# Shared expert of a mixture layer in parts of 128 hidden units, and token ranks from two products

## Chip, cores and metric

The kernel runs on one NeuronCore of a Trainium2 chip. The metric is device time in microseconds (us) of one execution of the whole program. A NeuronCore has TensorE (matrix products, with weight loads as separate instructions), VectorE, ScalarE, GpSimd (called POOL in the profile) and SyncE (SP, which here issues nearly all direct transfers). Each runs its own queue of instructions in order; semaphores order the engines among each other.

## The reference

A small language model tower in float32: token embeddings, one attention layer, and one mixture-of-experts layer, each of the last two behind a layer norm. Only the mixture layer matters here. It takes 4096 tokens (16 batches of 256) with 256 features, 8 experts of which each token uses 4, and one shared expert that every token uses. The hidden size is 682.

```python
def _swiglu(u, w1, w2, w3):
    h = jnp.einsum('...d,hd->...h', u, w1)
    v = jnp.einsum('...d,hd->...h', u, w2)
    return jnp.einsum('...h,dh->...d', jax.nn.sigmoid(h) * h * v, w3)
gate = jnp.einsum('bsd,ed->bse', x, Wg) + routing_bias
_, top_idx = jax.lax.top_k(gate, K)
mask = jax.nn.one_hot(top_idx, E, dtype=gate.dtype).sum(-2)
probs = jax.nn.softmax(jnp.where(mask > 0, gate, -jnp.inf), axis=-1)
weights = probs * mask
out = _swiglu(x, Ws1, Ws2, Ws3)          # the shared expert
# plus, for each routed expert, its _swiglu times the token's weight
```

## The kernel before

The program has four stages, one after the other: embedding and projections, attention, `route_and_share`, and `experts`. The change lies in `route_and_share` alone. Constants: `P` = 128 partitions, `T` = 256 tokens a batch, `NA` = 2 halves of a batch, `KC` = 2 halves of the 256 features, `NE` = 8 experts, `TOPK` = 4, `HF` = 682 hidden units, cut for both stages into `NHT` = 6 parts of `HT` = 114 units (684, the last two are padding).

`route_and_share` loops over the 16 batches. In a pass it computes for batch `it` the gate, the four experts of each token with their weights, each token's slot in its expert's list, and the shared expert; and it normalises and transposes batch `it + 1`. The loop of each engine is written out by hand, and the order within each is fixed.

- SP (L1620 to L1627): stores the normalised rows `xn` (L1620), loads the next batch into `h2s` (named h2in in the profile, L1622), loads a share of the routed experts' weights (L1623, L1624), waits for `summed`, loads `hres` (L1626) and stores `acc` (L1627). Ahead of the loop it loads small constants, the shared weights `W12s` (two transfers, L1608) and `W3s` (one, L1609), `hres`, and clears the slot table (L1613).
- TensorE: gate product `pR` (L1694); the up product `pU` (L1700), for each of 6 parts two factors times two feature halves, that is 24 products with weights of 128 rows by 114 columns, moving 256 tokens; the transposes of `xn` (L1674); the ranks `pP` (L1708 to L1712), five products with a 128 by 128 triangle (`before`) or all ones (`ones4`) and the choice mask `top` (topmask in the profile); then the down product `pD` (L1717), 12 products of 114 rows, six for each half of the batch. A float32 product is two weight loads and two product instructions in the trace, so 24 products are 48 instructions.
- ScalarE: the silu of each part (`sl`, L1929). After the second part it loads another table, takes the root for the next layer norm (L1911, L1914) and the exponentials of the gate (L1934), and loads the silu table back (L80). After the sixth part it copies the transposed rows (L1919).
- VectorE: `choose` (L1796 to L1812), `hidden_of(0)` (each is one `gT` at L1788, silu times the second factor), the statistics of the next batch (L1728 to L1735), `hidden_of(1)`, `order_of` (L1831 to L1837), `hidden_of(2)`, `xn` of the next batch (L1743), `hidden_of(3)`, `weigh` (L1817 to L1823), `hidden_of(4)`, `hidden_of(5)`, `place` (L1843 to L1861: slots, addresses and pairs), and at last `acc` (L1878), which adds `hres` and raises `summed`.
- POOL: with the addresses written, eight scatters of pairs into the slot table (L1661). Ahead of the loop it sets constants (L1636 to L1645) and seeds the table (L1651).

TensorE waits with a part t of the up product for `gT` of part t - 3 (four buffers in `pU`), with the transposes for `xn` of the next batch, with the ranks for the choice, and with the down product for all six `gT`. Behind the loop VectorE works out a table of tiles (L1892 to L1905), then the stage `experts` begins (its SP transfers at L1989).

Of the kernel before, what the change touches and what calls it, by code (L numbers as in the profile page):

```python
# [1506 lines left out]
def route_and_share(nc, sems, loaded, consts, h2_d, w12, w3, wg, bias, token_ids, firsts, pads, lists, W12, W3, w_in, carry, tile, expert, xn_d, out_rows, slot_d):  # L1507
# [5 lines left out]
    with ExitStack() as ctx:  # L1513
# [4 lines left out]
        def sig(name, per=1):  # L1518
            signals.append(Signal(nc, sems, "p4_" + name, per))
            return signals[-1]  # L1520

        W12s = sb("W12s", [P, KC, 2, NHT * HT])
        W3s = sb("W3s", [HT, NHT, D])
        wg_s = sb("wg_s", [P, KC, NE])
        bias_s = sb("bias_s", [P, NE])
        toks = sb("toks", [P, NT])
# [31 lines left out]
        pair = sb("pair", [P, NA, TOPK, 2])  # L1558
        pad = sb("pad", [P, 2 * NE * NTE])
        back, seed_f = sb("back", [P, 1]), sb("seed_f", [P, 4, NE])  # L1560
        seed_at = sb("seed_at", [P, NE], I32)
        sl = sb("sl", [HT, 3, T])
        gT = sb("gT", [HT, NHT, T])
        acc = sb("acc", [P, NA, D])
        zero4, step4, step_s = sb("zero4", [P, 1]), sb("step4", [P, 1]), sb("step_s", [P, 1])

# [14 lines left out]
        pD = ps("pD", [P, NA, D])  # L1581
        pX = ps("pX4", [P, KC, T])
        pR = ps("pR", [P, NA, NE])
        pP = ps("pP", [P, NA + 1, NE])

        table = sig("table")
        cleared, moved, carried, shared_in = sig("cleared"), sig("moved"), sig("carried"), sig("shared_in")
        h2_in, res_in, mean, root, normed = sig("h2_in", 16), sig("res_in", 16), sig("mean", 5), sig("root", 2), sig("normed", NA)
        xn_out, xt_p, xt, gate, gexp = sig("xn_out", 16), sig("xt_p"), sig("xt"), sig("gate"), sig("gexp")
        router, chosen, place_p, placed, pairs = sig("router", 12), sig("chosen"), sig("place_p"), sig("placed", 14), sig("pairs", 3)  # L1590
        told = sig("told")
        seed, seed_p, seeded = sig("seed"), sig("seed_p"), Signal(nc, sems, "p4_seeded", 16, first=0)
        padded = sig("padded")
# [7 lines left out]
        @block.sync  # L1601
        def _(sp):
            sp.dma_start(h2s[:], rows_of(h2_d, 0)).then_inc(h2_in.sem, 16)
            for dst, src in ((wg_s[:], wg.rearrange("(c p) n -> p c n", p=P)), (bias_s[:], bias.partition_broadcast(P)),
                             (toks[:], token_ids), (carry[:], firsts.partition_broadcast(P)), (pad[:], pads), *zip((tiles[:], nth[:], upto5[:].rearrange("p i j -> p (i j)"), first[:]), lists)):
                sp.dma_start(dst, src).then_inc(loaded.sem, 16)
            for c in range(KC):
                sp.dma_start(W12s[:, c].rearrange("p m n -> p (m n)"), w12[:, 0, c * 2 * NHT * HT:(c + 1) * 2 * NHT * HT]).then_inc(shared_in.sem, 16)  # L1608
            sp.dma_start(W3s[:].rearrange("p t n -> p (t n)"), w3[:, 0, :]).then_inc(shared_in.sem, 16)  # L1609
            sp.dma_start(hres[:], rows_of(h2_d, 0)).then_inc(res_in.sem, 16)  # L1610

            sp.wait_ge(padded.sem, padded.count(1))
            sp.dma_start(slot_d.rearrange("(p n) m -> p (n m)", p=P), pad[:]).then_inc(cleared.sem, 16)  # L1613

            up_share, down_share = NE * KC // B, NE * NHT // B
            w12_parts, w3_parts = w12.rearrange("p e (c n) -> p (e c) n", c=KC), w3.rearrange("p e (t n) -> p (e t) n", t=NHT)
            W12_parts, W3_parts = W12[:].rearrange("p e c m n -> p (e c) (m n)"), W3[:].rearrange("p e t n -> p (e t) n")
            with sp.Fori(0, B) as it:
                wait(sp, it, normed, NA)
                sp.dma_start(rows_of(xn_d, it), xn[:]).then_inc(xn_out.sem, 16)  # L1620

                sp.dma_start(h2s[:], rows_of(h2_d, (it + 1) % B)).then_inc(h2_in.sem, 16)  # L1622
                sp.dma_start(W12_parts[:, DS(it * up_share, up_share)], w12_parts[:, DS(it * up_share + KC, up_share)]).then_inc(w_in.sem, 16)  # L1623
                sp.dma_start(W3_parts[:, DS(it * down_share, down_share)], w3_parts[:, DS(it * down_share + NHT, down_share)]).then_inc(w_in.sem, 16)  # L1624
                wait(sp, it, summed, 1)
                sp.dma_start(hres[:], rows_of(h2_d, (it + 1) % B)).then_inc(res_in.sem, 16)  # L1626
                sp.dma_start(rows_of(out_rows, it), acc[:]).then_inc(stored.sem, 16)  # L1627
            sp.wait_ge(cleared.sem, cleared.count(16))
            sp.wait_ge(xn_out.sem, xn_out.count(16 * B))
            sp.wait_ge(stored.sem, stored.count(16 * B))  # L1630
            sp.wait_ge(res_in.sem, res_in.count(16 * (B + 1)))

        @block.gpsimd
        def _(pool):
            start(pool, signals + [w_in])
            pool.memset(zero4[:], 0.0).then_inc(consts.sem, 1)  # L1636
            pool.memset(ident4[:], 0.0).then_inc(consts.sem, 1)
            pool.memset(lower[:], 1.0).then_inc(consts.sem, 1)
# [13 lines left out]
                                        in_=pad[:, 0:2], in_offset=None).then_inc(seeded.sem, 16)  # L1652
            pool.wait_ge(seeded.sem, seeded.count(16 * NE))
            with pool.Fori(0, B) as it:
                wait(pool, it, placed, 14)
# [12 lines left out]
        def _(pe):  # L1668
# [16 lines left out]
            pe.wait_ge(seed.sem, seed.count(8))  # L1685
            mm(pP[:, 0, :], before[:], top[:, 0, :], start=True, stop=True).then_inc(seed_p.sem, 1)
            pe.wait_ge(seed.sem, seed.count(11))
            pe.wait_ge(shared_in.sem, shared_in.count(16 * 3))
            with pe.Fori(0, B) as it:
                wait(pe, it, xt, 1)  # L1690
                wait(pe, it, router, 0)
# [3 lines left out]
                last.then_inc(gate.sem, 1)  # L1695
                for t in range(NHT):
                    wait(pe, it, hidden, max(0, t - 3))
                    for m in range(2):
                        for c in range(KC):
                            last = mm(pU[0:HT, t % 4, m, :], W12s[:, c, m, t * HT:(t + 1) * HT], xT[:, c, :],  # L1700
                                      start=(c == 0), stop=(c == KC - 1))
                    last.then_inc(up.sem, 1)

# [1 line left out]
                transposes()  # L1705
                wait(pe, it, chosen, 1)
                wait(pe, it, placed, 0)
                mm(pP[:, 0, :], before[:], top[:, 0, :], start=True, stop=True)  # L1708
                mm(pP[:, 1, :], ones4[:], top[:, 0, :], start=True, stop=False)
                mm(pP[:, 1, :], before[:], top[:, 1, :], start=False, stop=True)  # L1710
                mm(pP[:, 2, :], ones4[:], top[:, 0, :], start=True, stop=False)
                mm(pP[:, 2, :], ones4[:], top[:, 1, :], start=False, stop=True).then_inc(place_p.sem, 1)  # L1712
                wait(pe, it, hidden, NHT)
                wait(pe, it, summed, 0)
                for a in range(NA):
                    for t in range(NHT):
                        last = mm(pD[:, a, :], gT[:, t, a * P:(a + 1) * P], W3s[:, t, :], start=(t == 0), stop=(t == NHT - 1))  # L1717
                last.then_inc(down.sem, 1)

        @block.vector  # L1720
        def _(dve):
# [62 lines left out]
            with dve.Fori(0, B) as it:  # L1784
                def hidden_of(t):
                    wait(dve, it, silu, t + 1)
                    wait(dve, it, down, 0)
                    dve.tensor_tensor(gT[:, t, :], sl[:, t % 3, :], pU[0:HT, t % 4, 1, :], ALU.mult).then_inc(hidden.sem, 1)  # L1788

                def chained(n):  # L1790
                    wait(dve, it, router, n)
# [48 lines left out]
                def place():  # L1840

                    wait(dve, it, place_p, 1)
                    dve.tensor_tensor(slot[:], pP[:, 0:NA, :], carry[:, None, :].broadcast_to([P, NA, NE]), ALU.add).then_inc(placed.sem, 1)  # L1843
                    step(7)
                    dve.tensor_tensor(carry[:], pP[:, NA, :], carry[:], ALU.add).then_inc(placed.sem, 1)
                    dve.tensor_tensor(hs[:], hot[:], slot[:].unsqueeze(2).broadcast_to([P, NA, TOPK, NE]), ALU.mult).then_inc(placed.sem, 1)
                    step(9)
                    dve.reduce_sum(slotf[:], hs[:], X).then_inc(placed.sem, 1)
                    step(10)
                    dve.tensor_copy(sloti[:], slotf[:]).then_inc(placed.sem, 1)  # L1850
                    step(11)
# [3 lines left out]
                    step(13)  # L1855
# [52 lines left out]
        def _(act):  # L1908
# [16 lines left out]
            with act.Fori(0, B) as it:  # L1925
                for t in range(NHT):
                    wait(act, it, up, t + 1)
                    wait(act, it, hidden, max(0, t - 2))
                    act.activation(sl[:, t % 3, :], pU[0:HT, t % 4, 0, :], ACT.Silu).then_inc(silu.sem, 1)  # L1929
                    if t == 1:  # L1930
                        load_table(act, False)
                        root_of(it + 1)
# [321 lines left out]
```

## Time and profile before

| what | us |
|---|---|
| median of three runs | 2867.01 |
| their lowest and highest | 2852.48 and 2870.17 |
| the profiled execution | 2850.47 |
| its span in the profile | 2848.7 |

| engine | busy us | share of the span |
|---|---|---|
| TensorE products | 2493.6 | 88% |
| TensorE weight loads | 1970.1 | 69% |
| VectorE | 1367.0 | 48% |
| GpSimd | 1190.5 | 42% |
| ScalarE | 874.3 | 31% |

All times in rows are microseconds from the span's start unless marked ns. An engine is busy while an instruction of it runs; weight loads (PEld) overlap products (PE). The end of a product is modelled, so successive products overlap in the rows. The routing loop runs from about 1412 to 1720 us, the routed experts from there to the end.

### The profile page before, as it was taken

The numbers are of one execution on the slowest core, as the hardware profiler recorded it, in microseconds if no ns is written. First come the engines' busy times: TensorE is split into PE (matmuls) and PEld (weight loads), VectorE is DVE, ScalarE is ACT, GpSimd is POOL, SyncE is SP. The second block draws the span as 40 slices with busy tenths as digits, with TensorE's granted clock in tenths as the row PEclk, the third lists the DMA queues.
The fourth block names the chain that finished last, engine by engine and source line by source line (L and its number), as shares of the span: only waits on it lengthen the run. The fifth ranks groups of instructions, "written<-read, shape, count | busy, mean of one in ns | idle before, by whom it ended". The sixth has DMA issues, their size and how long they took to land. (4 is left out here: it accounts for less than half of the span.)

```text
span 2848.7 us, 83601 instructions
## 1 busy us (share of the span) xinstructions
PE 2493.6 (88%) x28916; PEld 1970.1 (69%) x28917; DVE 1367.0 (48%) x3827; ACT 874.3 (31%) x2092; POOL 1190.5 (42%) x1217
## 2 busy tenths in 40 slices
PE   5878762888889888888599997999999999999997
PEld 3655542777777677777488885777777777777775
DVE  3567557667667667667455553222222222222222
ACT  2455440334434344444222321222212222212221
POOL 4455442544445455445243443333333333333333
PEclk9899885999999999999799998999999999999999
DMA  2343347455455545545433331122122122112111
GB/s 50 103 124 116 99 112 138 95 109 114 105 102 109 118 98 116 117 96 116 120 107 101 118 118 30 32 33 33 31 33 33 31 33 33 31 33 33 31 33 28
DMA packets 435246, 221.54 MB, mean 78 GB/s; under 512 B 285116, under 2 KB 417425, under 8 KB 432995
## 3 DMA queue, kind: packets, MB, share of 16 engines
q1 hardware_dynamic: 399202, 175.89, 25.0%
q0 software_dynamic: 35840, 42.44, 9.6%
q8 instruction: 188, 3.08, 0.5%
q14 instruction: 16, 0.12, 0.0%
HBM read 134.75 MB, written 83.50 MB: 77 GB/s over the span
## 5 line engine op out<-in xcount | busy, mean ns | idle before, releaser
L2065 PE MATMUL pD<-W,hT 114*128 x1620 | 374.7, 381 | 6.2 <-DVE hT L2124 6.2
L2065 PEld LDWEIGHTS pD<-W,hT 114*128 114x128 f32 x1620 | 309.1, 191 | 68.4 <-issue 6.5
L2048 PE MATMUL pH<-W,xT 128*128 x1080 | 334.5, 452 | 1.3 <-ACT xT L2151 1.3
L2048 PE MATMUL pV<-W,xT 128*128 x1080 | 332.1, 450 | 0.0
L1448 ACT ACTIVATE Ps<-pS,nm 128x224 f32<-128x224 f32 (+7 forms) x512 | 166.7, 379 | 466.1 <-DVE nm L1292 465.6
L2156 ACT ACTIVATE sl<-pH 128x682 f32<-128x682 f32 x135 | 99.8, 739 | 617.5 <-PE pH L2048 617.5
L2048 PEld LDWEIGHTS pH<-W,xT 128*128 128x128 f32 x1080 | 205.5, 190 | 89.1 <-issue 3.6
L2048 PEld LDWEIGHTS pV<-W,xT 128*128 128x128 f32 x1080 | 194.5, 190 | 78.6
L2017 POOL DMA_INDIRECT out<-y,sidx x135 | 214.9, 1592 | 70.7 <-issue 70.7
L1171 PE MATMUL pS<-KS,Qh 64*64 64x32 f32 (+7 forms) x2048 | 205.0, 307 | 24.2 <-ACT KS L1459 21.0
L2124 DVE COPY hT<-pT 114x256 f32<-114x256 f32 x135 | 57.2, 424 | 342.7 <-PE pT L2057 342.7
L2119 DVE TENSOR_TENSOR g<-sl,pV 128x682 f32<-128x682 f32 x135 | 116.9, 866 | 202.3 <-PE pV L2048 202.3
L2008 POOL TENSOR_TENSOR step<-zero 128x1 f32<-128x1 f32 x137 | 25.7, 188 | 389.2 <-DMA out<-y,sidx 373.8
L1700 PE MATMUL pU<-xT,W12s 128*114 128x256 f32 x768 | 170.9, 383 | 0.0
L245 POOL DMA_INDIRECT E<-in_emb,idx x152 | 145.9, 960 | 53.6 <-issue 53.5
L2009 POOL DMA_INDIRECT xs<-xn_scratch,gidx x137 | 136.5, 997 | 69.9 <-issue 68.9
L1171 PEld LDWEIGHTS pS<-KS,Qh 64*64 64x64 f32 x2048 | 126.0, 138 | 54.5 <-issue 48.0
L1173 PE MATMUL pK<-KS,Hb 64*64 64x128 f32 (+6 forms) x1792 | 154.6, 290 | 2.8 <-issue 2.8
L1700 PEld LDWEIGHTS pU<-xT,W12s 128*114 128x114 f32 x768 | 136.5, 180 | 28.3 <-DVE gT L1788 0.2
L1197 PE MATMUL pT<-ident,Ps 128*128 128x128 f32 (+3 forms) x776 | 130.8, 294 | 20.4 <-ACT PT L1480 18.9
L2130 DVE TENSOR_SCALAR y<-pD,wcol 128x256 f32<-128x256 f32 x135 | 65.3, 484 | 166.8 <-PE pD L2065 166.8
L1108 PE MATMUL pA<-Fs,Wb 64*64 64x64 f32 x2096 | 117.2, 237 | 31.3 <-DVE RW L1272 22.8
(294 smaller groups left out, 5193.6 us busy)
## 6 DMA issues: line engine op xcount, KB each, us to landing
heads_scratch<-FT SPq DMA_DIRECT2D x16, 1536.0 KB, 5.1
Fs<-heads_scratch SPq DMA_DIRECT2D x36, 512.0 KB
W<-in_w SPq DMA_DIRECT2D x16, 684.0 KB
Fw<-heads_scratch SPq DMA_DIRECT2D x19, 512.0 KB, 5.6
xt_scratch<-NPs SPq DMA_DIRECT2D x72, 128.0 KB, 3.0
lane_M<-xt_scratch SPq DMA_DIRECT2D x18, 512.0 KB, 5.2
Qb<-heads_scratch SPq DMA_DIRECT2D x72, 128.0 KB
Wb<-heads_scratch SPq DMA_DIRECT2D x72, 128.0 KB
```

The lines of the kernel that those rows point to most:

```text
L245: pool.indirect_dma_start(out=E[:, a, EO[i]:EO[i] + EW[i]], out_offset=None, in_=emb[i], in_offset=bass.IndirectOffsetOnAxis(ap=idx[:, a, ...
L1108: last = mm(gkq[pair(i), g, :].rearrange("p (b m t) -> p b m t", b=2, m=2), Wb[pair(i), n % 2, g, a, q, :, :], Fs[pair(i), n % 2, g, a, :, ...
L1171: mm(pS[pair(1 - i), b, g % 2, 0:w], Qh[pair(i), e % 2, g, :, :], KS[pair(i), e % 2, g, 0:w], start=(g % 2 == 0), stop=False)
L1173: mm(pK[pair(i), b, g % 2, 0:w], Hb[pair(i), e % 2, g, :, :], KS[pair(i), e % 2, g, 0:w], start=(g % 2 == 0), stop=False)
L1197: last = pe.transpose(pT[0:w, g, :], Ps[:, e % 2, g, P * second:P * second + w], ident3[:])
L1448: last = act.activation(Ps[:, e % 2, g, 0:CH * (c + 1)], pS[:, b, g % 2, 0:CH * (c + 1)], ACT.Exp, bias=nm[:, e % 2, g:g + 1])
L1700: last = mm(pU[0:HT, t % 4, m, :], W12s[:, c, m, t * HT:(t + 1) * HT], xT[:, c, :], start=(c == 0), stop=(c == KC - 1))
L2009: pool.indirect_dma_start(out=xs[:], out_offset=None, in_=xn_d, in_offset=bass.IndirectOffsetOnAxis(ap=gidx[:], axis=0)).then_inc(gathered ...
L2017: pool.indirect_dma_start(out=out_rows, out_offset=bass.IndirectOffsetOnAxis(ap=sidx[:], axis=0), in_=y[:], in_offset=None, compute_op=ALU ...
L2048: last = mm(bank[:, i, 0:HH], xT[:, c, :], W12[:, DS(e, 1), c, m, i * HH:(i + 1) * HH].rearrange("p o n -> p (o n)"), start=(c == 0), stop ...
L2065: last = mm(pD[:, 0:D], hT[:, t, :], W3[:, DS(e, 1), t, :].rearrange("p o n -> p (o n)"), start=(t == 0), stop=(t == NHT - 1))
L2119: dve.tensor_tensor(g[:, 0:HF].rearrange("p (i n) -> p i n", i=2), sl[:], pV[:, :, 0:HH], ALU.mult).then_inc(hidden.sem, 1)
```

## The change

The shared expert's 682 units are cut into five parts of 128 and one of 42. For the last part both factors come from one product: a weight tile `W12r` of 128 columns holds the 42 columns of the first factor from column 0, those of the second from column 64, and zeros elsewhere, which POOL writes ahead (`rest_zero`). `W3s` is laid out by 128 units too; since the array in memory stays cut by 114, it is loaded in 11 pieces. The down product contracts over 128 rows five times and over 42 rows once. For the ranks the triangle and the ones each multiply the masks of both halves of a batch in one product; VectorE adds up what the three accumulated products gave, through `carry1`. The arrays and the stage `experts` are unchanged.

```diff
+        NW = HF // P
+        HR = HF - NW * P
+        W12r = sb("W12r", [P, KC, P])
+        W3s = sb("W3s", [P, NHT, D])
+        in_part = [P] * NW + [HR]
...
+        carry1 = sb("carry1", [P, NE])
...
-        pP = ps("pP", [P, NA + 1, NE])
+        pP = ps("pP", [P, 2 * NA, NE])
...
-            sp.dma_start(W3s[:].rearrange("p t n -> p (t n)"), w3[:, 0, :]).then_inc(shared_in.sem, 16)
+            sp.wait_ge(rest_zero.sem, rest_zero.count(1))
+            for c in range(KC):
+                for m in range(2):
+                    of = (c * 2 + m) * NHT * HT + NW * P
+                    sp.dma_start(W12r[:, c, 64 * m:64 * m + HR], w12[:, 0, of:of + HR]).then_inc(shared_in.sem, 16)
+
+            u = 0
+            while u < HF:
+                rows = min(HT - u % HT, P - u % P, HF - u)
+                sp.dma_start(W3s[u % P:u % P + rows, u // P, :], w3[u % HT:u % HT + rows, 0, u // HT * D:(u // HT + 1) * D]).then_inc(shared_in.sem, 16)
+                u += rows
...
             start(pool, signals + [w_in])
+            pool.memset(W12r[:], 0.0).then_inc(rest_zero.sem, 1)
...
-            pe.wait_ge(shared_in.sem, shared_in.count(16 * 3))
+            pe.wait_ge(shared_in.sem, shared_in.count(16 * 17))
...
-                    for m in range(2):
+                    for m in range(2 if t < NW else 1):
                         for c in range(KC):
-                            last = mm(pU[0:HT, t % 4, m, :], W12s[:, c, m, t * HT:(t + 1) * HT], xT[:, c, :],
+                            last = mm(pU[:, t % 4, m, :], W12s[:, c, m, t * P:(t + 1) * P] if t < NW else W12r[:, c, :], xT[:, c, :],
                                       start=(c == 0), stop=(c == KC - 1))
...
-                mm(pP[:, 0, :], before[:], top[:, 0, :], start=True, stop=True)
-                mm(pP[:, 1, :], ones4[:], top[:, 0, :], start=True, stop=False)
-                mm(pP[:, 1, :], before[:], top[:, 1, :], start=False, stop=True)
-                mm(pP[:, 2, :], ones4[:], top[:, 0, :], start=True, stop=False)
-                mm(pP[:, 2, :], ones4[:], top[:, 1, :], start=False, stop=True).then_inc(place_p.sem, 1)
+                mm(pP[:, 0:NA, :], before[:], top[:], start=True, stop=True)
+                mm(pP[:, NA:2 * NA, :], ones4[:], top[:], start=True, stop=True).then_inc(place_p.sem, 1)
...
-                        last = mm(pD[:, a, :], gT[:, t, a * P:(a + 1) * P], W3s[:, t, :], start=(t == 0), stop=(t == NHT - 1))
+                        last = mm(pD[:, a, :], gT[0:in_part[t], t, a * P:(a + 1) * P], W3s[0:in_part[t], t, :], start=(t == 0), stop=(t == NHT - 1))
...
-                    dve.tensor_tensor(gT[:, t, :], sl[:, t % 3, :], pU[0:HT, t % 4, 1, :], ALU.mult).then_inc(hidden.sem, 1)
+                    second = pU[:, t % 4, 1, :] if t < NW else pU[64:64 + HR, t % 4, 0, :]
+                    dve.tensor_tensor(gT[0:in_part[t], t, :], sl[0:in_part[t], t % 3, :], second, ALU.mult).then_inc(hidden.sem, 1)
...
-                    dve.tensor_tensor(slot[:], pP[:, 0:NA, :], carry[:, None, :].broadcast_to([P, NA, NE]), ALU.add).then_inc(placed.sem, 1)
-                    step(7)
-                    dve.tensor_tensor(carry[:], pP[:, NA, :], carry[:], ALU.add).then_inc(placed.sem, 1)
+                    dve.tensor_tensor(carry1[:], pP[:, NA, :], carry[:], ALU.add).then_inc(placed.sem, 1)
+                    dve.tensor_tensor(slot[:, 0, :], pP[:, 0, :], carry[:], ALU.add).then_inc(placed.sem, 1)
+                    step(8)
+                    dve.tensor_tensor(slot[:, 1, :], pP[:, 1, :], carry1[:], ALU.add).then_inc(placed.sem, 1)
+                    dve.tensor_tensor(carry[:], pP[:, NA + 1, :], carry1[:], ALU.add).then_inc(placed.sem, 1)
+                    step(10)
...
-                    act.activation(sl[:, t % 3, :], pU[0:HT, t % 4, 0, :], ACT.Silu).then_inc(silu.sem, 1)
+                    act.activation(sl[0:in_part[t], t % 3, :], pU[0:in_part[t], t % 4, 0, :], ACT.Silu).then_inc(silu.sem, 1)
```

## Rows read from the trace of the kernel before

**Rows 1.** The page's first line: the profiled span.
```profile
span 2848.7 us, 83601 instructions
```

**Rows 2.** Busy time: start:end, length, PE, PEld, DVE, ACT, POOL, clock, DMA share, GB/s.
```profile
1412.00:1720.00 308.00, 299.24 (x1504) 252.00 (x1504) 159.09 (x719) 92.40 (x192) 131.97 (x148) 0.98 0.34 105
```

**Rows 3.** Waits of the routing loop: who waited for whom, us in total, times, longest.
```profile
DVE st L1728 <- DMA h2in<-h_scratch: 50.0, 15, 3.9
...
PE pX L1674 <- DVE xn L1743: 6.9, 14, 1.1
PEld pD L1717 <- DVE gT L1788: 3.1, 15, 0.2
```

**Rows 4.** Timeline of one pass, all engines: start, length, engine, line, operation, [idle before].
```profile
1567.08 0.69 DVE L1878 TENSOR_TENSOR acc<-pD,hres 128x512 f32<-128x512 f32 x1 [3.76 <-PE pD L1717]
...
1567.51 10.60 PE L1700 MATMUL pU<-xT,W12s 128*114 128x256 f32 x48
...
1570.02 0.39 SPq L1622 DMA_DIRECT2D h2in<-h_scratch  x1
...
1573.72 0.75 DVE L1728 BATCH_NORM_STATS2 st<-h2in 128x6 f32<-128x256 f32 x2 [3.30 <-DMA h2in<-h_scratch]
...
1575.71 1.28 ACT L80 ACT_TABLE_LOAD   x1
...
1579.52 0.75 DVE L1788 TENSOR_TENSOR gT<-sl,pU 114x256 f32<-114x256 f32 x2
```

**Rows 5.** Timeline of the same pass, products of TensorE alone.
```profile
1578.54 0.66 PE L1674 MATMUL pX<-ident,xn 128*128 128x128 f32 x4 [0.43 <-DVE xn L1743]
1579.03 0.29 PE L1708 MATMUL pP<-topmask,before 128*128 128x8 f32 x2
...
1579.84 0.37 PE L1712 MATMUL pP<-topmask,ones 128*128 128x8 f32 x2
1580.33 5.45 PE L1717 MATMUL pD<-W3s,gT 114*128 114x256 f32 x24
```

**Rows 6.** Timeline of TensorE in the first stage: products over 32 rows between full ones.
```profile
41.72 0.71 PE L562 MATMUL pE<-ident,Em 128*128 128x128 f32 x5
42.36 1.13 PE L593 MATMUL pX<-xAT,wB_s 32*128 32x256 f32 x4
43.42 2.00 PE L570 MATMUL pE<-projT_s,ET 128*128 128x256 f32 x8
```

**Rows 7.** Busy time as in rows 2, of stretches at and behind the ranks.
```profile
1519.30:1521.60 2.30, 1.71 (x15) 1.58 (x14) 2.19 (x10) 0.98 (x2) 0.00 (x0) 1.00 0.00 0
1522.70:1526.00 3.30, 3.30 (x9) 2.57 (x9) 0.78 (x6) 0.00 (x0) 1.53 (x3) 0.53 0.00 0
...
1558.70:1561.40 2.70, 1.68 (x15) 1.58 (x14) 2.58 (x11) 1.29 (x4) 0.00 (x0) 1.00 0.00 0
1561.40:1565.00 3.60, 3.58 (x17) 3.17 (x18) 1.72 (x11) 0.00 (x0) 1.06 (x2) 1.00 0.00 0
```

**Rows 8.** Timeline of TensorE: the down product of the pass at 1521.
```profile
1521.63 7.13 PE L1717 MATMUL pD<-W3s,gT 114*128 114x256 f32 x24
```

**Rows 9.** Timeline of the stage's start: shared weights, and the first gate product.
```profile
1396.34 0.90 SPq L1608 DMA_DIRECT2D W12s<-in_w  x2
...
1397.28 0.33 SPq L1609 DMA_DIRECT2D W3s<-in_w  x1
...
1412.03 1.87 PE L1694 MATMUL pR<-wg_s,xT 128*128 128x8 f32 x8 [7.62 <-DMA W3s<-in_w]
```

**Rows 10.** Timeline of the first pass: the last gT, the down product, placing.
```profile
1426.19 0.42 DVE L1788 TENSOR_TENSOR gT<-sl,pU 114x256 f32<-114x256 f32 x1 [0.41 <-ACT sl L1929]
...
1427.04 5.21 PE L1717 MATMUL pD<-W3s,gT 114*128 114x256 f32 x23
1427.22 0.17 DVE L1843 TENSOR_TENSOR slot<-pP,carry 128x16 f32<-128x16 f32 x1 [0.62 <-PE pP L1712]
```

**Rows 11.** Timeline of the stage's end: the last step of the list of tiles.
```profile
1728.71 0.22 DVE L1905 TENSOR_SCALAR expert<-ef 1x137 int32<-1x137 f32 x1
```

More of the change, by code:

```diff
@@ L1522, in route_and_share @@
         W12s = sb("W12s", [P, KC, 2, NHT * HT])
-        W3s = sb("W3s", [HT, NHT, D])
+        NW = HF // P
[3 more added lines that the diff above has]
+        in_part = [P] * NW + [HR]
         wg_s = sb("wg_s", [P, KC, NE])
@@ L1560, in route_and_share @@
         back, seed_f = sb("back", [P, 1]), sb("seed_f", [P, 4, NE])
+        carry1 = sb("carry1", [P, NE])
         seed_at = sb("seed_at", [P, NE], I32)
-        sl = sb("sl", [HT, 3, T])
-        gT = sb("gT", [HT, NHT, T])
+        sl = sb("sl", [P, 3, T])
+        gT = sb("gT", [P, NHT, T])
         acc = sb("acc", [P, NA, D])
@@ L1583, in route_and_share @@
         pR = ps("pR", [P, NA, NE])
-        pP = ps("pP", [P, NA + 1, NE])
-        table = sig("table")
+        pP = ps("pP", [P, 2 * NA, NE])
+        table, rest_zero = sig("table"), sig("rest_zero")
         cleared, moved, carried, shared_in = sig("cleared"), sig("moved"), sig("carried"), sig("shared_in")
@@ L1589, in route_and_share @@
         xn_out, xt_p, xt, gate, gexp = sig("xn_out", 16), sig("xt_p"), sig("xt"), sig("gate"), sig("gexp")
-        router, chosen, place_p, placed, pairs = sig("router", 12), sig("chosen"), sig("place_p"), sig("placed", 14), sig("pairs", 3)
+        router, chosen, place_p, placed, pairs = sig("router", 12), sig("chosen"), sig("place_p"), sig("placed", 16), sig("pairs", 3)
         told = sig("told")
@@ L1654, in _ @@
             with pool.Fori(0, B) as it:
-                wait(pool, it, placed, 14)
+                wait(pool, it, placed, 16)
                 wait(pool, it, pairs, 3)
@@ L1842, in place @@
                     wait(dve, it, place_p, 1)
-                    dve.tensor_tensor(slot[:], pP[:, 0:NA, :], carry[:, None, :].broadcast_to([P, NA, NE]), ALU.add).then_inc(placed.sem, 1)
-                    step(7)
-                    dve.tensor_tensor(carry[:], pP[:, NA, :], carry[:], ALU.add).then_inc(placed.sem, 1)
+                    dve.tensor_tensor(carry1[:], pP[:, NA, :], carry[:], ALU.add).then_inc(placed.sem, 1)
[4 more added lines that the diff above has]
+                    step(10)
                     dve.tensor_tensor(hs[:], hot[:], slot[:].unsqueeze(2).broadcast_to([P, NA, TOPK, NE]), ALU.mult).then_inc(placed.sem, 1)
-                    step(9)
+                    step(11)
                     dve.reduce_sum(slotf[:], hs[:], X).then_inc(placed.sem, 1)
-                    step(10)
+                    step(12)
                     dve.tensor_copy(sloti[:], slotf[:]).then_inc(placed.sem, 1)
-                    step(11)
+                    step(13)
                     wait(dve, it, told, 0)
@@ L1854, in place @@
                     dve.tensor_scalar(lo[:], sloti[:], P.bit_length() - 1, None, ALU.logical_shift_right).then_inc(placed.sem, 1)
-                    step(13)
+                    step(15)
                     dve.tensor_tensor(addr[:], hi[:], lo[:], ALU.bitwise_or).then_inc(placed.sem, 1)
```

## The prediction

> **What bounds the kernel now.** I read the page first, then the busy time by stage, the waits of the stage that is changed, and one of its passes instruction by instruction. The page gives the profiled span, 2848.7 us [rows 1]; the execution took 2850.5 us, so 1.8 us lie around it. All that changes is in the routing stage. Its loop, 16 passes over a batch of 256 tokens, fills about 1412 to 1720 us, and TensorE is busy in 299 of these 308 us at a mean clock of 0.98 [rows 2]. By that row alone, each TensorE instruction taken out would shorten the kernel. The waits speak against it: in 14 passes TensorE stands still before L1674 until VectorE has written xn, in 15 before L1717 until gT is there, and VectorE waits 50.0 us in 15 passes for the transfer of h2in [rows 3].
>
> One pass shows the ring these waits make [rows 4, 5]. The down product L1717 of the pass before is done, and acc (1567.08, 0.69 us) releases SP, which issues hres, out, xn_scratch and then h2in at 1570.02. VectorE can start on its statistics at 1573.72. From there ve, rstd, gx on ScalarE and a table load from 1575.71 to 1576.99 lead to silu 2, gT 2, xn, gT 3, the weights, and gT 4 and 5 from 1579.52 to 1580.27. L1717 starts at 1580.33 and lasts 5.45 us, and the ring closes with the next acc. The up product L1700 (1567.51 to 1578.11) lies beside this ring and ends 0.43 us before xn is there. From the start of the statistics to L1674 it is 4.8 us in this pass (1573.72 to 1578.54), and the same in the 14 others after the first. So TensorE is full but not in command: a pass of 18.9 us is set by transfer, VectorE, ScalarE and the 5.45 us of L1717.
>
> **The change, part by part.** Up product: 48 instructions in 10.60 us are 0.22 us each [rows 4]. Five parts of four products and one of two are 22 products, or 44 instructions, instead of 24 and 48, so 4 x 0.22 = 0.88 us less in a pass. Its cover is the ring: xn comes at the same time, the wait before L1674 grows from some 0.4 to 1.3 us, and nothing is gained in 15 passes. If the ring were not there it would be 0.88 us a pass.
>
> Ranks: five products between 1579.03 and about 1580.15 are 10 instructions of 0.11 us [rows 5]. Two products leave 4, so 0.67 us less (16 columns instead of 8 matter little, since it is the weight load that sets 0.11 us; the bounds are 0.67 and, were 16 columns twice as dear, 0.22 us). They lie beside gT 3 to 5, and L1717 waits for gT 5 in 15 passes [rows 3]. Gain again 0; bare, it would be 0.67 us.
>
> In the first pass h2in was fetched early. There TensorE is in command: gT 5 runs at 1426.19 and L1717 starts at 1427.04 [rows 10]. With the up product 0.88 us shorter, silu 5, gT 5 and L1717 move up by about that: -0.9 us, once.
>
> Activations and products on 128 instead of 114 partitions have the same 256 elements in a row: 0. The last gT reads 42 partitions with its second factor 64 partitions higher, again 256 elements a row: I take 0.42 us as now, and would know no row for more.
>
> Down product: still 24 instructions of 256 columns, but four of them now contract over 42 rows, between products over 128. No row here has 42. The nearest are products over 32 rows at L593, between others over 128 [rows 6]. L562 ends at 42.43, the four over 32 rows at 43.49: 1.06 us for what takes 4 x 0.22 = 0.88 us, so 0.18 us more on the way in. The eight of L570 behind them end at 45.42, 1.93 us later instead of 1.76, so 0.17 us more on the way out. The other passes of that stage repeat it. The other bound is that of 114 rows, which is what L1717 has now and costs nothing. Between 32 and 114 I take 42 to behave as 32. Before L1717 ends there are three such changes (in and out for the first half of the batch, in for the second; the fourth falls before the next gate product, where TensorE has slack): 3 x 0.18 = 0.54 us in the ring, and over 16 passes +8.6 us. The bounds are 0 and 8.6 us.
>
> One rule of the Trainium skill would take this term away. The page "TensorE: Matmul & The Clock Gate", section "Why this matters for your kernels", says that a single product over 32 rows takes as long as one over 128. By it L1717 stays at 5.45 us and the sum below falls by 8.6 us. The row above shows 0.18 us at each change of rows. The page "TensorEngine Tiling (Array Packing)", section "Key Properties", has the array drain when its tiling mode changes, which is what this row looks like, if 42 rows are such a mode.
>
> Clock: between the up product and L1717 TensorE does only transposes, ranks and waiting. Of 15 such stretches of 2.0 to 2.8 us, two are followed by the lower clock: after 1519.3 to 1521.6 the granted clock is 0.53 from 1522.7 to 1526.0, that is, almost all at 1.2 GHz; the other is the last pass. After 1558.7 to 1561.4, which is longer, it stays at 1.00, 2.4 GHz [rows 7]. A fall lands on L1717: 7.13 instead of 5.45 us, 1.68 us straight into the ring [rows 8]. The change makes each stretch 0.88 us longer and takes work out of it. So falls become more frequent; the trace gives no more than the bounds, 2 as now and all 16, and since 0.88 us is much against 2.2 us I take 9. That is 7 more: 7 x 1.68 = +11.8 us, with bounds 0 and 14 x 1.68 = 23.5 us.
>
> Start of the stage: the first gate product waits until 1412.03 for W3s, which SP issued at 1397.28 as one transfer behind W12s [rows 9]. In its place SP waits for rest_zero and issues 4 transfers of 42-element runs and 11 pieces of W3s. POOL's new clearing is over long before SP comes to that wait, one memset of 256 elements a row, well under 1 us, in front of work that has slack until 1412. At about 0.45 us an issue (W12s: two in 0.90 us) the last piece is issued at about 1397.3 + 14 x 0.45 = 1403.6. Behind it on SP are hres, the clearing of slot_scratch, xn_scratch, h2in and two transfers of W, each 6.3 us later than now. They then no longer share the engines with W3s, which helps it; 1 KB runs instead of 6 KB ones hinder it. The bounds: the last piece lands 3 us after its issue, 1407 (-5 us), or it comes 4 us later than now (+4 us). I take -1.0 us. What is behind has cover: the seeds of POOL have until 1429, h2in until 1418.
>
> A second rule sits here. The Trainium skill, "DMA: Bandwidth & Descriptors", section "Why a DMA increments its semaphore by 16 and not by 1", gives a transfer the largest number of engines up to 16 that divides its rows: 6 for 114, but 2 for the pieces of 86 and 58. Added up, the first engine would carry 125 KB where it carries 114 KB now, and the start would not be earlier: -1.0 would become about 0.
>
> Placing: carry1, both halves of slot and carry instead of two additions, two more of about 0.17 us [rows 10] and one more link, so some 0.3 us until addr is written. What waits behind them on VectorE is acc, which has nothing to do for 3.8 us before L1717 ends; POOL's scatters have 8 us. At the very end VectorE's list of tiles (to 1728.93) is last, not POOL [rows 11]. Cost 0, and 0.3 us if POOL were last there.
>
> **Sum.** 0 (up) + 0 (ranks) - 0.9 (first pass) + 8.6 (changes of rows) + 11.8 (clock) - 1.0 (start) + 0 (placing) = +18.5 us. Against the profiled execution: 2850.5 + 18.5 = 2869 us. That execution was the shortest of four; the three timed ones took 2852.5, 2867.0 and 2870.2, and the mean of all four is 2860.0. I put the change on this mean: **2878.5 us**, 11.5 above the median shown.
>
> **Rivals.** (a) TensorE is in command after all and everything removed comes off: 16 x (0.88 + 0.67) = -24.8 us, 2835. For it speaks its 97% of the stage, against it the wait before L1674 in 14 passes. Chance 0.04. (b) 42 rows are charged like 114 and the clock falls as often as now: -1.9 us, 2858. Chance 0.10. (c) Changes of rows are charged, the clock falls no more often: +6.7 us, 2867. For it speaks the stretch at 1558.7, longer than the one at 1519.3 and yet without a fall. Chance 0.13. (d) No charge for 42 rows, but the clock falls more often: +9.9 us, 2870. Chance 0.08. (e) The other side, slower: TensorE's clock falls behind nearly every stretch, on L1717. The sum is 8.6 + 23.5 - 1.9 = +30 us, 2890; it passes 1% of 2860, 28.6 us, from 15 falls on. Chance 0.13. The forecast, both terms and some 5 to 12 falls, has the remaining 0.52.
>
> About 1% is what a measurement of this kernel can tell from no change. Slower by more than that: (e) and the top of the forecast, 0.16. Faster by more: part of (a), 0.02. Within 1%: 0.82. The range reaches from (b) on a short execution, 2850, to (e) on a long one, 2867 + 30 = 2897; leaving out less than 2 in 10: 2852 to 2897 us.
>
> **What would show it.** After the change the wait before L1674 should be about 1.3 us in 15 passes, the time from statistics to L1674 still 4.8 us, and L1717's start still set by gT 5. L1717 should last about 6.0 us where the clock is full, and 7.6 where it is not; passes should be 19.5 us and, where the clock fell, 21. I am wrong if passes become shorter than 18.9 us (the ring is not what I think), if L1717 stays at 5.45 us, or if the stage's clock stays at 0.98.

## The result, and the profile after

| | before | after |
|---|---|---|
| median of 20 runs, us | 2857.2 | 2877.3 |
| lowest and highest, us | 2839.6 and 2873.7 | 2859.5 and 2893.2 |
| profiled span, us | 2848.7 | 2883.5 |
| routing loop, first gate product to end of the last down product, us | 308.0 | 328.8 |
| passes in which the clock fell on the down product | 2 of 16 | 9 of 16 |

The changed kernel is slower by 0.7%: ratio 1.0069, 95% interval 1.0048 to 1.0091; 2877.3 us were measured where 2878.5 had been forecast. TensorE does less in the loop and the loop takes 20.8 us more.

The waits of the loop after the change, who waited for whom, us in total, times, longest, answer to [rows 3]:

```profile
DVE st L1742 <- DMA h2in<-h_scratch: 44.5, 15, 3.4
...
PEld pD L1731 <- issue: 16.8, 48, 0.7
PEld pD L1731 <- DVE gT L1803: 15.8, 16, 1.0
...
PE pX L1691 <- DVE xn L1757: 14.6, 15, 1.4
PE pD L1731 <- DVE gT L1803: 14.2, 16, 0.9
```

TensorE's wait before the transposes has gone from 6.9 to 14.6 us, that before the down product from 3.1 to 15.8 us: the work that was taken out has become waiting. The line with `issue` is new. 48 times a weight load of the down product comes late without waiting for anything that the profile shows, 0.35 us each.

The timeline after the change, products of TensorE alone, around the down products of two passes, answers to [rows 5]:

```profile
1520.17 0.66 PE L1691 MATMUL pX<-ident,xn 128*128 128x128 f32 x4 [0.86 <-DVE xn L1757]
1520.66 0.29 PE L1725 MATMUL pP<-topmask,before 128*128 128x16 f32 x2
...
1522.09 7.72 PE L1731 MATMUL pD<-W3s,gT 128*128 128x256 f32 x24 [0.91 <-DVE gT L1803]
1529.74 1.06 PE L1711 MATMUL pR<-wg_s,xT 128*128 128x8 f32 x8
...
1562.21 0.66 PE L1691 MATMUL pX<-ident,xn 128*128 128x128 f32 x4 [0.86 <-DVE xn L1757]
1562.70 0.29 PE L1725 MATMUL pP<-topmask,before 128*128 128x16 f32 x2
...
1564.13 6.03 PE L1731 MATMUL pD<-W3s,gT 128*128 128x256 f32 x24 [0.91 <-DVE gT L1803]
1570.09 1.06 PE L1711 MATMUL pR<-wg_s,xT 128*128 128x8 f32 x8
```

The down product takes 6.03 us at full clock, against 5.45 [rows 5], and up to 7.72 us where the clock fell, against 7.13 [rows 8]. The statistics of the pass at 1557.39 lead to the transposes at 1562.21: 4.82 us, as before.

The weight loads of one down product, first half of the batch and second:

```profile
1502.69 2.02 PEld L1731 LDWEIGHTS pD<-W3s,gT 128*128 128x128 f32 x10 [1.00 <-DVE gT L1803]
1505.04 0.29 PEld L1731 LDWEIGHTS pD<-W3s,gT 42*128 42x128 f32 x2 [0.33 <-issue]
1505.67 2.02 PEld L1731 LDWEIGHTS pD<-W3s,gT 128*128 128x128 f32 x10 [0.33 <-issue]
1508.03 0.29 PEld L1731 LDWEIGHTS pD<-W3s,gT 42*128 42x128 f32 x2 [0.33 <-issue]
1508.65 0.52 PEld L1711 LDWEIGHTS pR<-wg_s,xT 128*128 128x128 f32 x4 [0.33 <-issue]
```

Each change between 128 and 42 rows, four of them, holds the next weight load back by 0.33 us; the last one lies behind the down product.

Busy time of the whole loop and of two stretches with what follows them: start:end, length, PE, PEld, DVE, ACT, POOL, clock, DMA share, GB/s. They answer to [rows 2, 7]:

```profile
1427.00:1755.00 328.00, 299.19 (x1343) 241.08 (x1343) 166.20 (x751) 92.31 (x192) 130.77 (x148) 0.94 0.32 99
1541.10:1543.10 2.00, 1.01 (x8) 0.91 (x8) 1.85 (x8) 0.60 (x1) 0.00 (x0) 0.96 0.07 28
1543.40:1546.80 3.40, 3.40 (x10) 2.70 (x10) 1.77 (x11) 0.00 (x0) 0.77 (x2) 0.57 0.00 0
1562.00:1564.00 2.00, 1.01 (x8) 0.91 (x8) 1.85 (x8) 0.60 (x1) 0.00 (x0) 1.00 0.00 0
1564.10:1567.70 3.60, 3.57 (x15) 2.65 (x16) 2.02 (x13) 0.00 (x0) 0.72 (x2) 1.00 0.00 0
```

The clock over the loop is 0.94 where it was 0.98. TensorE does the same in both stretches; behind the first it is granted 0.57, almost all at 1.2 GHz, behind the second 1.00, 2.4 GHz.

**Where the 34.8 us between the two profiled spans are.** 16.5 us lie ahead of the stage that was changed: its first transfer is issued at 1392.22 before and 1408.67 after, with the same code up to there. That is scatter. In the eight experiments below the first gate product starts anywhere from 1409.5 to 1433.2 us. From the first transfer to the first gate product it is 19.8 before and 18.1 after, -1.7 us; the loop, +20.8 us; from its end to the end of the program, -0.8 us. Since the part ahead of the stage scatters by more than the whole effect, the experiments are read by the loop's own length first, by whole times second.

The loop's +20.8 us come apart in the two traces as follows, to within 0.2 us: 9.3 us of longer down products at full clock (16 times 0.58), 11.4 us more in falls of the clock, 1.9 us between transposes and down product (15 times 0.13), 2.0 us less from acc to the issue of h2in, 0.1 us less from there to the statistics, and 0.4 us more in the first pass.

Lengths of the loop and numbers of falls are of one profiled execution each. That the falls are not those of one execution alone is seen in the granted clock over the whole program: its mean is 0.937 in the 20 runs of the changed kernel and 0.941 and 0.940 in the 23 and 13 runs of the kernel before that stand beside the experiments. It is 0.931 in the four runs over 128 rows, and 0.942 in the ten with two unneeded products. The profiled execution of before was the shortest of its four, so 2 falls may be few for that kernel.

### The profile page after: what moved, and what is told of

Same layout as the page of the kernel before. It is cut to its first block and busy times, and to the rows that moved or that the text cites. A ratio compares the mean times of both kernels' runs of the same rounds, so it can differ in the third digit from the quotient of the medians.

```text
span 2883.5 us, 83345 instructions
## 1 busy us (share of the span) xinstructions
PE 2506.4 (87%) x28756; PEld 1967.5 (68%) x28757; DVE 1374.9 (48%) x3859; ACT 875.8 (30%) x2092; POOL 1191.5 (41%) x1218
## 5 line engine op out<-in xcount | busy, mean ns | idle before, releaser
L1171 PE MATMUL pS<-KS,Qh 64*64 64x32 f32 (+7 forms) x2048 | 207.5, 309 | 29.3 <-issue 16.6
L1197 PE MATMUL pT<-ident,Ps 128*128 128x128 f32 (+3 forms) x776 | 133.0, 298 | 20.3 <-ACT PT L1480 19.6
L1717 PE MATMUL pU<-xT,W12s 128*128 128x256 f32 x640 | 144.7, 386 | 0.0
L1678 POOL DMA_INDIRECT slot_scratch<-pair,addr x128 | 125.1, 977 | 44.1 <-issue 44.1
```

The lines of the kernel that those rows point to most:

```text
L1171: mm(pS[pair(1 - i), b, g % 2, 0:w], Qh[pair(i), e % 2, g, :, :], KS[pair(i), e % 2, g, 0:w], start=(g % 2 == 0), stop=False)
L1197: last = pe.transpose(pT[0:w, g, :], Ps[:, e % 2, g, P * second:P * second + w], ident3[:])
L1678: pool.indirect_dma_start(out=slot_d, out_offset=bass.IndirectOffsetOnAxis(ap=addr[:, a, k:k + 1], axis=0), in_=pair[:, a, k, :], in_offse ...
L1717: last = mm(pU[:, t % 4, m, :], W12s[:, c, m, t * P:(t + 1) * P] if t < NW else W12r[:, c, :], xT[:, c, :], start=(c == 0), stop=(c == KC ...
```

## The experiments

All are compared with the kernel before on the same chip, whose medians were 2862.4 and 2862.6 us. The down product over 128 rows, in the names of the runs, contracts its last part of 42 units over 128 rows too, with zeros in the rows behind.

| run | ratio, 95% interval | loop us | passes with a fall | down product at full clock us |
|---|---|---|---|---|
| down over 128 rows | 1.0107 (1.0087 to 1.0127) | 328.1 | 11 | 5.45 |
| two unneeded products | 1.0013 (1.0000 to 1.0027) | 318.9 | 2 | 6.03 |
| both | 1.0005 (0.9978 to 1.0032) | 315.7 | 4 | 5.45 |
| ranks alone | 1.0004 (0.9981 to 1.0026) | 318.0 | 5 | 5.45 |
| last gT over 128, down over 128 | one run, 2868.7 us | 329.0 | 13 | 5.45 |
| before, early h2in | 0.9935 (0.9910 to 0.9961) | 291.7 | 0 | 5.43 |
| after, early h2in | 0.9922 (0.9905 to 0.9938) | 286.1 | 0 | 6.03 |
| down over 128, early h2in | 0.9868 (0.9836 to 0.9901) | 275.1 | 0 | 5.45 |

### Down product over 128 rows

```diff
+            pool.memset(W3s[:, NW, :], 0.0).then_inc(rest_zero.sem, 1)
+            pool.memset(gT[:, NW, :], 0.0).then_inc(rest_zero.sem, 1)
...
-                        last = mm(pD[:, a, :], gT[0:in_part[t], t, a * P:(a + 1) * P], W3s[0:in_part[t], t, :], start=(t == 0), stop=(t == NHT - 1))
+                        last = mm(pD[:, a, :], gT[:, t, a * P:(a + 1) * P], W3s[:, t, :], start=(t == 0), stop=(t == NHT - 1))
```

> The changed kernel, but the down product contracts over 128 rows in its last part too; rows 42 to 127 of both operands are cleared once ahead of the loop. Nothing else differs. Loop time is taken from the first gate product to the end of the last down product: 308.0 us before, 328.8 us in the changed kernel. Theory 1 (a change between products over 42 and over 128 rows costs 0.18 us, and three of them lie in the ring): the down product takes 5.45 us instead of 6.03, passes at full clock 18.8 us instead of 19.4, the loop some 9 us less than the changed kernel; the clock still falls behind about half of the stretches, since the up product is as short as in the changed kernel. Rival 2 (the down product is longer for another reason, such as operands of 128 instead of 114 rows): it stays at 6.03 us. Rival 3 (it is the changes of rows that make the clock fall): the falls go back to about 2 of 16 and the loop is near 308 us.

Timeline of TensorE, products:

```profile
1456.89 5.45 PE L1733 MATMUL pD<-W3s,gT 128*128 128x256 f32 x24 [0.91 <-DVE gT L1806]
...
1474.36 0.66 PE L1693 MATMUL pX<-ident,xn 128*128 128x128 f32 x4 [1.64 <-DVE xn L1759]
```

The down product is back at 5.45 us, 0.58 us less, and the line with `issue` is gone. So the 0.58 us are the changes of rows, three of 0.19 us, and not the 128 rows; rival 2 falls. Rival 3 falls too: without any change of rows the clock fell in 11 of 16 passes, more often than with them. The loop stayed as long as in the changed kernel (328.1 us), where I had expected 9 us less, and passes at full clock took 19.1 to 19.8 us, not 18.8. Two things took the saving back. The falls added 20.4 us to the 16 down products (their lengths less 5.45 us each), against 14.7 us in the changed kernel (less 6.03). And the transfer of h2in was slower in this execution, 3.98 us from issue to the statistics against 3.72 on the mean of 15 passes, 4.0 us in all. The first pass was 1.2 us shorter. Why the clock fell more often is not shown. It goes with a longer stretch from the end of the up product to the down product, 3.36 us on the mean against 2.89, since the fourth change of rows no longer delays the next gate product and h2in came later. Taken alone, the repair does not pay: its ratio, 1.0107, is above the 1.0069 of the changed kernel. The two were measured in different sessions and their intervals just overlap.

### Two unneeded products

```diff
+                for c in range(KC):
+                    mm(pX[:, 0, :], W12s[:, c, 0, 0:P], xT[:, c, :], start=(c == 0), stop=(c == KC - 1))
                 wait(pe, it + 1, normed, NA)
                 transposes()
```

> The changed kernel with two more products of 256 tokens after the up product, written where the transposes overwrite them: work that nobody needs and that gives TensorE back the 0.88 us. Theory 1 (the falls of the clock come from the longer stretch without full products between the up product and the down product): the passes at full clock stay at 19.4 us, since the ring does not pass through these products, the down product stays at 6.03 us, but the falls go from 9 back to about 2 to 4 of 16, and the loop gets some 8 to 12 us shorter than in the changed kernel although TensorE does more. Rival 2 (TensorE's amount of work sets the pass): every pass gets 0.88 us longer, the loop some 14 us. Rival 3 (the changes of rows make the clock fall): 9 falls as before, the loop unchanged.

```profile
1470.56 1.03 PE L1722 MATMUL pX<-xT,W12s 128*128 128x256 f32 x4
1471.51 0.66 PE L1691 MATMUL pX<-ident,xn 128*128 128x128 f32 x4
...
1473.44 6.03 PE L1733 MATMUL pD<-W3s,gT 128*128 128x256 f32 x24 [0.92 <-DVE gT L1805]
```

With 0.88 us more work on TensorE in each pass the loop got 9.9 us shorter: 318.9 us. Passes at full clock took 19.2 to 20.0 us (19.3 to 20.0 in the changed kernel), the falls went from 9 to 2. The whole times agree: the ratio is 1.0013 over ten runs, below the interval of the changed kernel. That is theory 1, and it shows both of its halves: work at this place costs nothing, since the ring passes it by, and its absence makes the clock fall more often.

### Both at once

This is the run over 128 rows with the two products of the run above; it has no edit of its own.

> The changed kernel with both costs taken away in one: down product over 128 rows, and the two unneeded products after the up product. SP's order is as in the kernel before. Theory 1 (the loss is the changes of rows and the falls of the clock and nothing else of size): passes at full clock 19.0 us (18.9 and 0.13 for the last gT), 2 to 4 falls of 16, loop 308 to 314 us, ratio 0.998 to 1.002. Rival 2 (a third cost of some us remains, in the start or on VectorE): loop 318 us or more with few falls.

The ratio is that of the kernel before, 1.0005. The loop is 315.7 us with 4 falls, a little over what theory 1 said; passes at full clock took 19.05 to 19.8 us, not 19.0. In the waits, VectorE stood 52.3 us for h2in in 15 passes:

```profile
DVE st L1746 <- DMA h2in<-h_scratch: 52.3, 15, 3.9
```

This is 2.3 us more than in [rows 3]. From the issue of h2in to the statistics it is 4.04 us on the mean of 15 passes, against 3.73 in the kernel before. The time of that transfer differs from execution to execution and goes straight into the ring. The 7.6 us by which this loop is longer than that of before (308.0 us) come apart with no third cost of some us: 3.4 us for two more falls, 4.7 us for the transfer, 1.9 us from transposes to down product, 2.0 us less from acc to the issue of h2in, and 0.3 us less in the first pass.

### The rank part alone, on the kernel before

```diff
-                mm(pP[:, 0, :], before[:], top[:, 0, :], start=True, stop=True)
...
+                mm(pP[:, 0:NA, :], before[:], top[:], start=True, stop=True)
+                mm(pP[:, NA:2 * NA, :], ones4[:], top[:], start=True, stop=True).then_inc(place_p.sem, 1)
```

> The kernel before with the rank part of the change alone: two products instead of five, and the two more additions on VectorE; shared expert in parts of 114 as before. Theory 1: the ranks lie beside gT 3 to 5, so passes at full clock stay at 18.9 us and the start of the down product is still set by gT 5; the wait before it grows from 0.2 to about 0.9 us. The falls of the clock may grow a little, as 0.67 us of light work is now waiting. Loop 308 us, up to 8 more with more falls. Rival (ranks are in the path): 0.67 us less a pass, the loop some 10 us shorter.

```profile
1470.77 0.66 PE L1675 MATMUL pX<-ident,xn 128*128 128x128 f32 x4 [0.44 <-DVE xn L1741]
...
1472.57 5.45 PE L1715 MATMUL pD<-W3s,gT 114*128 114x256 f32 x24 [0.80 <-DVE gT L1786]
```

From transposes to down product it is 1.80 us, as before [rows 5]; the wait in it grew from 0.2 to 0.8 us. Nothing was gained, as the whole time says too. The loop was 318.0 us, 2 us over the top of what I expected: 5 falls, and h2in slower in this execution, 4.1 us from issue to the statistics on the mean of 15 passes against 3.7 us.

### The last gT over 128 partitions, on the run over 128 rows

```diff
-                    second = pU[:, t % 4, 1, :] if t < NW else pU[64:64 + HR, t % 4, 0, :]
-                    dve.tensor_tensor(gT[0:in_part[t], t, :], sl[0:in_part[t], t % 3, :], second, ALU.mult).then_inc(hidden.sem, 1)
+                    second = pU[:, t % 4, 1 if t < NW else 0, :]
+                    dve.tensor_tensor(gT[:, t, :], sl[:, t % 3, :], second, ALU.mult).then_inc(hidden.sem, 1)
...
-                    act.activation(sl[0:in_part[t], t % 3, :], pU[0:in_part[t], t % 4, 0, :], ACT.Silu).then_inc(silu.sem, 1)
+                    act.activation(sl[:, t % 3, :], pU[:, t % 4, 0, :], ACT.Silu).then_inc(silu.sem, 1)
```

> The changed kernel with the down product over 128 rows, and with the last gT and the last silu over all 128 partitions, both factors of gT from the same partitions (so the second factor of the last 42 units is left out: the first stands in its place). It looks only at the pair gT 4 and gT 5, which take 0.88 us together in the changed kernel and 0.75 us before. Theory A (two operations of one form overlap by 0.09 us, and the last one differs from its neighbour in partitions): 0.75 us again, and 1.79 us from the transposes to the down product instead of 1.92. Theory B (the pair is longer because of 128 instead of 114 partitions): 0.88 us stays.

This kernel leaves out the second factor of the last 42 units, so its output is not that of the reference; it serves for the time of the pair alone.

gT 4 and gT 5 of the changed kernel, and of this run, timeline of VectorE:

```profile
1461.19 0.88 DVE L1803 TENSOR_TENSOR gT<-sl,pU 128x256 f32<-128x256 f32 x2
```

```profile
1484.68 0.75 DVE L1806 TENSOR_TENSOR gT<-sl,pU 128x256 f32<-128x256 f32 x2
```

Theory A: two operations over the same partitions follow each other with an overlap, and one over 42 partitions with its second factor 64 higher does not overlap with its neighbour. Which of the two, the number or the offset, was not tried. With the down product right behind, this is 0.13 us a pass: from transposes to down product it takes 1.79 us here and 1.92 in the changed kernel. The clock fell in 13 of 16 passes here, once more without a change of rows.

### SP's order: h2in as soon as xn is written

```diff
+            def first_of(n):
+                wait(sp, n, normed, NA)
+                sp.dma_start(rows_of(xn_d, n), xn[:]).then_inc(xn_out.sem, 16)
+                sp.dma_start(h2s[:], rows_of(h2_d, (n + 1) % B)).then_inc(h2_in.sem, 16)
...
+            def second_of(n):
+                wait(sp, n, summed, 1)
+                sp.dma_start(hres[:], rows_of(h2_d, (n + 1) % B)).then_inc(res_in.sem, 16)
+                sp.dma_start(rows_of(out_rows, n), acc[:]).then_inc(stored.sem, 16)
...
-            with sp.Fori(0, B) as it:
...
+            first_of(0)
+            with sp.Fori(0, B - 1) as it:
+                first_of(it + 1)
+                second_of(it)
+            second_of(B - 1)
```

The same edit was made on three kernels. On the run over 128 rows:

> The changed kernel with the down product over 128 rows, and SP's order changed: the store of xn and the load of h2in for the next batch are issued as soon as xn is written, ahead of the wait for acc, instead of behind it. Theory 1 (the ring over acc, SP, h2in, statistics, table load and xn sets a pass): with the load 7 us earlier the ring is open, TensorE sets the pass, the wait of the statistics for h2in is gone, a pass is 17.2 to 17.6 us, the stretch without full products is about 1.4 us and the clock never falls; the loop is 280 to 286 us, some 25 us shorter than before, ratio to before about 0.991. Rival 2 (something else in the pass, such as the table loads of ScalarE or VectorE's own work of some 10 us, sets it): passes stay at 18.8 us and the ratio at 1.00.

On the kernel before:

> The kernel before, with nothing of the change but SP's order: the store of xn and the load of h2in are issued as soon as xn is written. Theory 1 (with the early load TensorE sets the pass, as in the run with the down product over 128 rows, whose pass is 16.93 us): a pass costs the 16.93 us of that run plus the work that the change took out, 0.88 us of up product, and the 0.67 us of ranks where they lie in the path, so 17.8 to 18.5 us; no falls of the clock; loop 290 to 298 us, against 308 us. Rival 2 (the early load alone gave it all and the change is worth nothing even without the ring): pass 16.9 us.

On the changed kernel:

> The changed kernel with SP's order changed as in the run before this, down product still over 42 rows in its last part. Theory 1 (three changes between 42 and 128 rows in the down product and the fourth before the gate product, all now in TensorE's path): pass 16.93 + 4 x 0.19 = 17.7 us, down product 6.03 us, no falls, loop 287 us. Rival 2 (the fourth change is hidden even now): 17.5 us.

Timelines of TensorE, products, first for the kernel before with this order:

```profile
1569.96 0.60 PE L1681 MATMUL pX<-ident,xn 128*128 128x128 f32 x4
...
1571.43 5.43 PE L1724 MATMUL pD<-W3s,gT 114*128 114x256 f32 x24
1576.69 0.96 PE L1701 MATMUL pR<-wg_s,xT 128*128 128x8 f32 x8
```

and for the one over 128 rows:

```profile
1565.19 1.03 PE L1726 MATMUL pU<-xT,W12r 128*128 128x256 f32 x4
1566.05 0.60 PE L1700 MATMUL pX<-ident,xn 128*128 128x128 f32 x4
...
1567.30 5.45 PE L1740 MATMUL pD<-W3s,gT 128*128 128x256 f32 x24 [0.29 <-DVE gT L1813]
```

and for the changed kernel, with the waits of its weight loads (us in total, times, longest), where `pR` is the gate product behind the down product:

```profile
1698.97 0.60 PE L1698 MATMUL pX<-ident,xn 128*128 128x128 f32 x4
...
1700.22 6.03 PE L1738 MATMUL pD<-W3s,gT 128*128 128x256 f32 x24 [0.30 <-DVE gT L1810]
```

```profile
PEld pD L1738 <- issue: 15.9, 48, 0.3
PEld pR L1718 <- issue: 5.0, 15, 0.3
```

None of the three waits for xn any more, and no statistics wait for h2in. The passes became equal to a few hundredths: 17.98 us for the kernel before, 17.71 for the changed one, 16.93 over 128 rows; no fall on any of the 48 down products. This opens the ring, and only now does work taken off TensorE shorten the pass. From 17.98 to 16.93 it is 1.05 us, nearly all of it in two terms: 0.86 us of up product (10.60 and 9.74 us) and 0.22 of the 0.67 us of ranks (1.47 and 1.25 us from transposes to down product), the rest of which is a wait for gT. From 16.93 to 17.71 it is 0.78 us, four changes of rows at 0.195: the fourth, hidden in the ring, is now in the path. The expectations for the kernel before and for the changed one were met. For the one over 128 rows the gain was larger than I had forecast: a pass of 17.2 to 17.6 us, a loop of 280 to 286 and a ratio of about 0.991, where 16.93 us, 275.1 us and 0.9868 were measured. This version is faster than both kernels. Whole times can't tell the early load on the kernel before (0.9935) from that on the changed one (0.9922), as the intervals overlap; the 0.27 us a pass between them are seen in the traces.

## Why the prediction was right or wrong

- **The ring, and the up product worth nothing in it**: shown. Its proof is not the wait, but that 0.88 us of unneeded work cost nothing and that opening the ring made the same 0.88 us count. Passes took 19.3 to 20.0 us at full clock and 21.0 to 21.4 us behind a fall, where 19.5 and 21 were forecast.
- **Ranks worth nothing**: shown, by the run with them alone.
- **Changes of rows, 3 x 0.18 us**: shown, 0.58 us a pass; 9.3 us over 16 passes where 8.6 were forecast. 42 rows behave as 32. The Trainium skill, "TensorEngine Tiling (Array Packing)", section "Key Properties", has a change of tiling mode drain the array; the trace agrees in its shape, with 0.33 us of idle weight load at each change; that 42 rows are such a mode is not shown. The rule of the Trainium skill, "TensorE: Matmul & The Clock Gate", section "Why this matters for your kernels", that a product over 32 rows takes as long as one over 128, would have taken the term away. Here going to 42 rows and back does cost, and by that rule the sum would have been +9.9 us, where 20.1 us were measured.
- **Falls of the clock, 9 with 7 more than before**: the profiled execution had 9, and 11.4 us more of them than before, where 11.8 were forecast. The mechanism is shown by the unneeded products (9 falls to 2). The stretches grew from 2.26 to 2.89 us on the mean, 0.63 and not 0.88 us, and the wait before the transposes to 0.97 us and not 1.3. The fourth change of rows, which was given to TensorE's slack, takes 0.19 us of that wait, and SP's shorter way to h2in another 0.13. The number was a middle between far bounds, not worked out; the same stretch gave 11 and 13 falls in two other runs, so the agreement to the unit is luck.
- **The first pass, -0.9 us**: not shown. From its gate product to its down product it took 15.4 us where it had taken 15.0 (1412.03 to 1427.04, and 1426.77 to 1442.21), +0.4 us. But this length scatters by more than the term. The clock rises during the first up product (granted on the mean 0.84 from 1412.1 to 1426 before, 0.76 from 1427 to 1441 after), and the first 40 of its instructions took anything from 10.3 to 11.8 us in the ten traces. With the up product of before it was 14.7, 15.0 and 16.6 us to the down product, with the new one and no unneeded products 14.3 to 15.7 us in five traces, means 15.4 and 15.1. The step was priced at full clock, and where in the product the clock rises differs from execution to execution.
- **The last gT, 0.42 us as now**: this step failed. The operation takes 0.42 us but lost its overlap with its neighbour: 0.13 us a pass, 2 us in all. The same came back at a place that the prediction does not name: from hres to h2in on SP it is 2.22 us before (1567.80 and 1570.02) and 2.09 us after, 0.13 us a pass. Why was not tried.
- **Start, -1.0 us**: -1.7 us between the two profiled executions, and -1.0 on the mean of all. From the first transfer of W12s to the first gate product it is 14.7 to 15.7 us in the three traces with one transfer of W3s, and 13.6 to 14.9 in the seven with 11 pieces, means 15.1 and 14.1. On the mean this speaks against the other reading in the prediction, that the start would not be earlier, though the two spreads overlap. The 11 pieces were issued in 4.59 us, close to the pitch assumed.
- **Placing, 0**: as said; nothing waited for it.
- **The point of reference**: the forecast stood on the mean of four executions, 2860.0 us; 20 runs of before have their median at 2857.2. The sum of +18.5 us was low by 1.6 us against the two medians, 20.1 us. That the time came out within 1.2 us is luck in part: the mean was 2.8 us too high and the sum too low.

## What to carry to other kernels

Before work is taken off a full engine, follow the loop round by its waits. If the ring passes that engine by, the saving becomes idle time, and on TensorE that idle time can cost the clock for the work behind it. Open the ring first, here by moving one load ahead of a wait on its queue; the same edit of the products, which had made the loop 20.8 us longer, then made it 5.7 us shorter (291.7 to 286.1), and with the last part over 128 rows 16.6 us shorter. A last part as short as 42 rows belongs in full rows padded with zeros when it stands between full ones; parts of 114 rows had no such cost [rows 5]. Judge that repair with the ring open, since alone it gained nothing.

## What the runs showed that was not expected

- Work that nobody needs made the changed kernel's loop shorter, from 328.8 to 318.9 us, as it stood between the up product and the transposes.
- A repair that saves 0.58 us in each pass left the loop as long as it was (328.1 us), as the falls went from 9 to 11 passes, two of them taking 3.0 us instead of 1.7, and the transfer of h2in was slower.
- With the ring open, the passes repeat to within 0.03 us (but for the last one over 128 rows, 17.08); the scatter of a pass at full clock before (18.6 to 19.6 us) was the transfer of h2in, which took 3.4 to 4.35 us from issue to use.
